# A graph layer on one core: edge loads ahead of the table stores, eight table buffers, and dense work that ends three steps sooner

**Profiler page.** How to read it: one execution, slowest core, us unless ns; L and a number is a source line. 1 busy time by engine, 2 the same in 40 slices (tenths; PEclk the granted TensorE clock), 3 DMA queues, 4 the chain that set the end, 5 groups by cost and what they waited for, 6 DMA issues and landing times.

```text
span 1349.3 us, 25797 instructions
## 1 busy us (share of the span) xinstructions
PE 1277.9 (95%) x8811; PEld 901.8 (67%) x8811; DVE 1093.3 (81%) x3730; ACT 584.2 (43%) x1123; POOL 950.6 (70%) x1005
## 2 busy tenths in 40 slices
PE   5576899999999999999999999999999999999997
PEld 2343677777777777777777777777776666666664
DVE  6098999888988888988899889897777877778752
ACT  3366545444544445444454444443333333334330
POOL 2234777777777777777777777777777777777773
PEclk8797899999999999999999999999999999999999
DMA  6536232223323234332223232342222222222221
GB/s 217 158 135 190 79 88 72 72 76 88 91 72 94 80 113 154 92 94 73 72 78 94 71 94 76 116 142 65 64 65 68 67 71 65 58 71 66 71 65 49
DMA packets 95393, 122.27 MB, mean 91 GB/s; under 512 B 20213, under 2 KB 74072, under 8 KB 95263
## 3 DMA queue, kind: packets, MB, share of 16 engines
q0 software_dynamic: 30464, 62.45, 17.6%
q1 hardware_dynamic: 63921, 57.14, 13.2%
q10 hardware_dynamic: 878, 1.02, 0.2%
HBM read 94.85 MB, written 25.68 MB: 89 GB/s over the span
## 4 chain that ended last, share of the span: by engine, by line
PE 61%; POOL 21%; issue 7%; DVE 7%; DMA 2%; ACT 1%; SPq 1%; DVEq 0%; POOLq 0%; ACTq 0%
PE ps L768 27%; POOL rows L608 20%; PE ps L752 17%; PE ps L731 9%; PE ps L790 3%; DMA message_table<-work 2%; DVE arena L1174 2%; PE ps L788 1%; DVE lhot L1188 1%; PE ps L668 1%; SPq L497 0%; ACT arena L919 0%; DVE work L1282 0%; PE ps L775 0%; PE ps L787 0%
## 5 line engine op out<-in xcount | busy, mean ns | idle before, releaser
L608 POOL DMA_INDIRECT rows<-message_table,idx x952 | 925.9, 973 | 303.3 <-issue 287.4
L919 ACT CAST arena<-ps 128x490 f16<-128x490 f32 (+2 forms) x924 | 494.5, 612 | 646.6 <-PE ps L752 644.3
L768 PE MATMUL ps<-mem,arena 128*128 128x384 bf16 x3234 | 593.2, 326 | 2.0 <-DVE mem L1287 2.0
L1174 DVE TENSOR_SCALAR arena<-iota_j,jkey 128x392 bf16<-128x392 f16 (+3 forms) x1716 | 458.4, 332 | 28.8 <-PE ps L752 27.8
L768 PEld LDWEIGHTS ps<-mem,arena 128*128 128x128 f16 x3234 | 314.1, 100 | 186.8 <-issue 5.7
L752 PE MATMUL ps<-arena,lhot 128*128 128x98 bf16 (+5 forms) x2376 | 354.3, 284 | 5.4 <-ACT arena L919 2.8
L1188 DVE TENSOR_TENSOR lhot<-ps,lkey 128x512 bf16<-128x512 f32 (+1 forms) x394 | 284.2, 721 | 0.0
L752 PEld LDWEIGHTS ps<-arena,lhot 128*128 128x128 bf16 x2376 | 207.8, 99 | 81.5 <-issue 10.3
L731 PEld LDWEIGHTS ps<-onehot,rows 128*128 128x128 f32 x1904 | 239.5, 193 | 26.8 <-DMA rows<-message_table,idx 12.6
L731 PE MATMUL ps<-onehot,rows 128*128 128x27 f32 x1904 | 237.2, 265 | 9.8 <-DMA rows<-message_table,idx 5.2
L1256 DVE TENSOR_TENSOR acc<-ps,acc 128x60 f32 (+1 forms) x370 | 80.1, 217 | 157.8 <-PE ps L731 133.3
(11 more groups left out here) (126 smaller groups left out, 466.2 us busy)
## 6 DMA issues: line engine op xcount, KB each, us to landing
rows<-message_table,idx POOLq DMA_INDIRECT x952
message_table<-work SPq DMA_DIRECT2D x49, 192.0 KB, 2.0
work<-message_table SPq DMA_DIRECT2D x21, 448.0 KB, 3.9
kept_planes<-work SPq DMA_DIRECT2D x14, 672.0 KB, 3.2
mem<-kept_planes SPq DMA_DIRECT2D x14, 672.0 KB, 4.5
own_hT<-work SPq DMA_DIRECT2D x49, 64.0 KB, 2.0
work<-own_hT SPq DMA_DIRECT2D x49, 64.0 KB
xr<-in_x_dram SPq DMA_DIRECT2D x48, 64.0 KB
```

Source lines behind the costliest of these rows:

```text
L608: pool.indirect_dma_start(out=rows[:, s % SLOTS, u, :], out_offset=None, in_=table_rows, in_offset=bass.IndirectOffsetOnAxis(ap=idx[:, gro ...
L768: m = pe.matmul(psQ[q % 2][0:BW * SL, 0:3 * D], counts[q % 2][:, c * MC + e, :], planes[:, c * MC + e, :, :].rearrange("p v d -> p (v d)") ...
L919: act.copy(counts[q % 2][:, :, a:a + n], psB[m % 3][:, 0:HB * n].rearrange("p (w h) -> p h w", w=n)).then_inc(d_count, 1)
L1174: dve.tensor_scalar(to, iota_j[:, 0:HB * D_WID[u]], float(t * JT), jkey[:, w, u:u + 1], ALU.add, ALU.is_equal)
```

**Timings so far.**

| | us |
|---|---|
| median of three runs | 1352.59 |
| lowest and highest | 1347.68, 1352.82 |
| the profiled execution | 1351.4 |
| its span | 1349.3 |
| TensorE busy | 1277.9 (95%) |
| VectorE busy | 1093.3 (81%) |
| GpSimd busy | 950.6 (70%) |
| ScalarE busy | 584.2 (43%) |

**Reference program.**

```python
h = jnp.maximum(_layernorm(x, axis=-1), 0.0)
src = h[edge_src]
parts = [relu(h)]
for t in range(3):
    msg = relu(src @ W_e[t].T + b_e[t])
    msg = where((edge_type == t)[:, None], msg, 0)
    parts.append(segment_sum(msg, edge_dst, num_segments=N))
agg = concatenate(parts, axis=1)
for t in range(3):
    o = agg @ W_n[t].T + b_n[t]
    updated = where((node_type == t)[:, None], o, updated)
return x + updated + h
```

**Modification.**

1. SyncE's order: two loads of x, then all 20 edge loads (their waits for the pads included), then the stores. The rest of x follows in six loads of four blocks behind the stores of blocks 0 to 5, and two small ones behind block 6. The loads have other shapes: the second part of the near groups is cut at 96 rows (`G16`), with the other 13 apart; the dense tiles are loaded as 48 rows (`LR`), four of them (`LEAD`) belonging to groups that are gathered anyway. GpSimd overwrites the types of these four rows with the padding value once the edges have landed, and the dense chain on VectorE waits for that (`lead_ok`).
2. Table rows have eight buffers (MN): four in `msg`, four in slots of `rows` that no gather uses yet. A ReLU waits for the store of eight blocks before.
3. VectorE takes the inverses of chunk 1 at once, and the statistics of chunk 2 whole, when all of x is there.
4. D1 is NS - 7 in place of NS - 4: dense work ends at step 231, not 234.
5. In `plan` a block that is ready after D1 may be finished in the step in which it is ready + 1 on TensorE, one sooner. In TensorE's finish, the wait for the additions stands behind the first two products.
6. In a step, VectorE makes the dense additions ahead of the group's, and the counts follow.

```diff
+MN = 8
+XB = 4
-DEVIATE = (7, 18)
+DEVIATE = (6, 18)
+LEAD = 4
-    D0, D1 = 1, NS - 4
+    D0, D1 = 1, NS - 7
...
-            fin.append(max(ready[i] + 1, fin[-1] + apart if fin else 0))
+            after = 0 if ready[i] > D1 else 1
+            fin.append(max(ready[i] + after, fin[-1] + apart if fin else 0))
...
+            def more_groups(to, e0):
+                sp.dma_start(near(to)[0:G16, 1, :], e0[P * GE:(P + G16) * GE]
+                             .rearrange("(r j) -> r j", j=GE)).then_inc(edges_in, 16)
...
+            for c in range(2):
+                load_x_rows(CUTS[c], CUTS[c + 1], c)
+            for a in arrays:
+                first_groups(*a)
             sp.wait_ge(pads, 3)
+            for a in arrays:
+                more_groups(*a)
+                dense_rows(*a)
...
+            for a in arrays:
+                last_groups(*a)
+
             for i in range(NB):
...
-                sp.dma_start(table[i * P:(i + 1) * P, :], msg[:, i % UN, :]).then_inc(tab_out[i % UN], 16)
-                for k in range(i, min(i + 1, EDGE_LOADS)):
-                    load_edges(k)
+                sp.dma_start(table[i * P:(i + 1) * P, :], msg_at(i)).then_inc(tab_out[i % MN], 16)
+                if i < X_PARTS:
+                    a = CHUNKS[1] + i * XB
+                    load_x_rows(a, min(a + XB, NF), 2)
...
+            pool.wait_ge(edges_in, 16 * EDGE_LOADS)
+            for h in range(2):
+                pool.memset(far(e_typ)[h * HALF:h * HALF + LEAD, :], PAD_TYPE).then_inc(lead_ok, 1)
...
-                pe.wait_ge(acc_add, THROUGH[READY[i]])
                 pe.matmul(to[:, 0:TD], ones[:, :], bn_all[:, :], start=True, stop=False)
                 pe.matmul(to[:, 0:TD], hT_own[:, j % 4, :], wnT[:, 0, :], start=False, stop=False)
+                pe.wait_ge(acc_add, THROUGH[READY[i]])
...
-                if i >= UN:
-                    act.wait_ge(tab_out[i % UN], 16 * (i // UN))
+                if i >= MN:
+                    act.wait_ge(tab_out[i % MN], 16 * (i // MN))
...
+                for q in adds_of(s):
+                    dense_add(q)
                 if s < NS:
                     add(s)
-                for q in adds_of(s):
-                    dense_add(q)
```

More of the change, by code:

```diff
@@ L180, in build @@
                 ADD_D.append(n)
+        if s < NS:
+            n += 1
+            ADD_S.append(n)
         THROUGH.append(n)
@@ L308, in build, with msg_at @@
         msg = work[:, 0:4 * TD].rearrange("p (s t) -> p s t", s=4)
+        more = rows[:, SB_:SLOTS, :, :].rearrange("p s u d -> p (s u d)")
+        def msg_at(i):
+            s = i % MN
+            return msg[:, s, :] if s < UN else more[:, (s - UN) * TD:(s - UN + 1) * TD]
         h = work[:, 4 * TD:4 * TD + 4 * D].rearrange("p (s d) -> p s d", s=4)
@@ L369, in build @@
         tab_msg = [sem(f"tab_msg{i}") for i in range(UN)]
-        tab_out = [sem(f"tab_out{i}") for i in range(UN)]
+        tab_out = [sem(f"tab_out{i}") for i in range(MN)]
         landed = [sem(f"landed{i}") for i in range(SLOTS)]
@@ L423, in build @@
         fb_stage = arena[:, 6 * TD:7 * TD].rearrange("p (t d) -> p t d", t=T)
-        ROWS_OUT = [16 * len(range(s, NB, UN)) for s in range(UN)]
+        ROWS_OUT = [16 * len(range(s, NB, MN)) for s in range(MN)]
         SETS = "AAAAAADDDADADDA"
@@ L459, in _, with load_x_rows @@
         def _(sp):
-            for c in range(3):
-                a, b = CUTS[c], min(CUTS[c + 1], NF)
+            def load_x_rows(a, b, c):
                 sp.dma_start(xb[:, a * D:b * D],
                              x[a * P:b * P, :].rearrange("(b p) d -> p b d", p=P)).then_inc(x_in[c], 16)
-            sp.wait_ge(xpad, 1)
-            sp.dma_start(xb[0:NR16, NF * D:NB * D], x[NF * P:NF * P + NR16, :]).then_inc(x_in[2], 16)
-            sp.dma_start(xb[NR16:NR, NF * D:NB * D], x[NF * P + NR16:N, :]).then_inc(x_in[2], 16)
@@ L495, in _ @@
+            for a in arrays:
+                first_groups(*a)
+            sp.wait_ge(pads, 3)
+            for a in arrays:
+                more_groups(*a)
+                dense_rows(*a)
+            for h in range(2):
+                sp.dma_start(e_aux[h * HALF:h * HALF + LR, :].rearrange("w (a j) -> w a j", a=2),
+                             dense_tiles(dst)[:, 0:D_AT + 1:D_AT, :]).then_inc(edges_in, 16)
+            for a in arrays:
+                last_groups(*a)
             for i in range(NB):
@@ L589, in _ @@
                       allow_small_or_imprecise_dtypes=True).then_inc(consts, 1)
+            pool.wait_ge(consts, 6)
+            pool.wait_ge(edges_in, 16 * EDGE_LOADS)
+            for h in range(2):
+                pool.memset(far(e_typ)[h * HALF:h * HALF + LEAD, :], PAD_TYPE).then_inc(lead_ok, 1)
+                pool.wait_ge(lead_ok, h + 1)
             for k in range(ZEROES):
@@ L601, in _ @@
             pool.wait_ge(turn_a, IDX + SB_)
-            for s in range(UN):
+            for s in range(MN):
                 pool.wait_ge(tab_out[s], ROWS_OUT[s])
@@ L1084, in _ @@
             chunk_stats(CUTS[1], CUTS[2])
[L1085 to L1087 removed]
             inverses(1)
[L1089 removed]
+            dve.wait_ge(x_in[2], 16 * (X_PARTS + 2))
+            chunk_stats(CUTS[2], CUTS[3])
             def parts(a, u):
```

72 lines of the change are left out of this document (32 added, 40 removed).

**Outcome.** Change in run time: -2.6%.

| | us |
|---|---|
| changed kernel, median of four runs (lowest, highest) | 1315.20 (1313.48, 1319.53) |
| kernel before, median of four runs on the same chip | 1352.70 (1347.68, 1353.11) |
| ratio, 95% interval | 0.9736 (0.9703 to 0.9769) |
| span of the profiled execution, after and before | 1311.4, 1349.3 |

The kernel became 2.6% faster: 37.5 us by the medians, 37.9 by the two spans. The forecast was 1310, with 1303 to 1324 around it.

A forecast was written before the change was run, and what follows sets the result against it. The prediction took GpSimd's gathers, 5.11 us a step, to bound the loop, with TensorE second at 5.02. From 1351.4 us it took 33 for an earlier start and 8.5 at the end, giving 1310, range 1303 to 1324.

The forecast's parts named there:

- The edge loads ahead of the stores: Front: x landed by 25.5 us, edge chain from 32.5 instead of 65.65, first gather at 82; 33 us less, bounds 24 to 36.
- The lower bound of the gain, 24: Front: least gain in us, if transfers run at 250 GB/s or stores come between and x is late by 9.
- 109 rows: Edge loads: 109 rows get one DMA engine, 96 and 48 get 16, 13 get 13, so the jams don't come back.
- Rival (a): Front gains less: x lands late or some load jams once or twice, chain at 40 to 47, 1317 to 1325; chance 0.17.
- Does the table keep up?: Message table: block 34 at 57 us, 3 us ahead of need; eight buffers take away the wait for stores.
- Dense work in 231 steps: Loop: TensorE 5.07 us a step, under GpSimd's 5.11; lag 9 to 11 at step 231, back to 1.5 at the end.
- Rival (c): Tail gives nothing: TensorE arrives 5 to 10 us late at the last group, 1315 to 1320; chance 0.10.
- Late blocks sooner: End: one finish behind the last group instead of four; 8.5 us less after allowing 1.5, bounds 3.5 to 10.
- Dense additions first: VectorE's order within a step: changes no work, priced at nothing.
- Rival (b): TensorE's clock falls in the table stage, about 20 of the 33 us lost, 1330; chance 0.05.
- The sum: Whole kernel: profiled execution of 1351.4 us less 33 at the front and 8.5 at the end, 1310.

The follow-up runs named there:

- w1_aligned: Changed kernel with the source and type arrays' dense tiles read from a 512-byte-aligned address, so the output differs from the reference: 1317.38 us in one run.
- w2_44: Changed kernel with the dense tiles loaded as 44 rows again, no lead tiles and no memset of them: 1313.81 us, ratio 0.9717 to the kernel before.
- x3_halves: Changed kernel with the dense tiles' lower partition half loaded on SyncE's queue and the upper on ScalarE's: 1313.79 us, ratio 0.9706 to the kernel before.
- y4_109: Changed kernel with one 109-row edge load again in place of 96 + 13 (three arrays), still ahead of the stores: 1337.53 us, ratio 0.9914 to the kernel before.
- x4_x_first: Changed kernel with all of x loaded ahead of the edges: 1312.68 us, ratio 0.9692 to the kernel before.
- y3_four: Changed kernel with four buffers for table rows in place of eight: 1315.53 us, ratio 0.9744 to the kernel before.
- x1_front: Changed kernel with its last three parts undone (dense work to step 234, finishes and order of additions as before): 1324.82 us, ratio 0.9797 to the kernel before.
- y1_d1: Changed kernel with only D1 as before, so dense work ends at step 234: 1323.50 us, ratio 0.9791 to the kernel before.
- z4_zero: z2_mixed with 13 of GpSimd's accumulator memsets moved ahead of its wait for the edges: 1305.22 us, ratio 0.9655 to the kernel before.
- x2_back: Kernel before with only the change's last three parts (dense work to step 231, late blocks sooner, dense additions first): 1340.80 us, ratio 0.9912.
- y2_adds_last: Changed kernel with VectorE's dense additions again behind the group's addition: 1313.88 us, ratio 0.9718 to the kernel before.
- z2_mixed: Changed kernel with all x first, then 128- and 96-row edge loads, other edge loads behind stores of blocks 0 to 7: 1309.81 us, ratio 0.9703 to before.

**Why the prediction was right, and where it was off.**

**The edge loads ahead of the stores: mechanism right, 26 in place of 33.** Two of the prediction's own signs were missed: the edge chain at 31 to 35 us (it was 39.1) and the first gather at 80 to 84 (88.6), which is 1.4 us short of the 90 past which it called itself wrong. Yet each link was there: x whole, then VectorE's statistics in 6.6 us (6.5 forecast), then the chain, then the first gather 49.5 us later (49.5 forecast, 82 - 32.5). The mis-sized term is the transfer of the bytes. I took 5.1 MB at 401 GB/s for loads of another shape. That rate wasn't even that of x alone, as the prediction has it: in this window the queue of SyncE moved 0.36 MB and that of ScalarE, with the weights, 0.44, in packets of 2 KB. The dense loads ran at 184 to 210: edges landed at 23.6 (forecast 15), the first store left at 17.7 (15.7), x was whole at 32.5 (25.5). The lower bound of the gain, 24, was worked out with 250 GB/s, a rate for which the prediction gives no row, and 26 lies just above it. The rows had a hint: in the earlier trace rows two short stretches peak at 241 and 246 GB/s, and by their bytes (some 140 KB each) each may be a 44-row load of 154 KB; I looked there only for the 20 to 31. w1_aligned, w2_44 and the packets take three other causes away (address, number of engines, size of the packets), and x3_halves speaks for the partition side without proving it: why the rate under two queues stayed near 257, and not near 329, these runs don't explain.

**109 rows.** The one disputed step, and the jams did not come back. y4_109 puts the shape back with everything else held: windows at 23 to 26 GB/s, chain 21.7 us later. Rival (a), one or two jams, would have been right had that shape stayed; with all three in front of the stores even 1317 to 1325 was too low a price for it.

**Does the table keep up?** Yes, by the forecast's margin: block 34's ReLU on ScalarE stood at 63.7, block 35's on VectorE at 67.58, after the chain. That the slack was small is what x4_x_first ran into. Eight buffers, which I had credited with taking the wait away, did so, but the wait costs nothing behind the chain (y3_four).

**Dense work in 231 steps.** GpSimd kept its pace, 5.10 us a step (5.11). TensorE's lag behind its gathers was 15.7 us at step 16 (15.8), 13.6 at step 176 (11 forecast), 9.3 at 231 (9 to 11), and 1.64 at the last group (1.5, the landing). At step 176 the lag was larger than forecast, but it fell in time. The step of 5.02 us, from which 11 was worked out, came from one trace: with D1 as before the lag there was 2.0 in that trace, but 7.7 in x1_front's and 9.0 in y1_d1's, from about the same start. Rival (c) didn't happen here; z4_zero, where gathers start 10 us sooner, is where it begins.

**Late blocks sooner.** 10.0 us in the trace against 8.5: the 1.5 us that I allowed for a TensorE coming late weren't needed. The end alone is 12.0 by medians (x2_back). The prediction credited D1 only with making room; y1_d1 shows that without it the other edits gain nothing that can be told from noise (18.6 us from the last group to the end in both).

**Dense additions first.** Nothing, as priced (y2_adds_last).

**Rival (b)** was there in a small form. After ScalarE's wait of 3.66 us TensorE had stood still, and its granted clock in the windows was 0.50, its 1.2 GHz level, from 23 to 29 us. Its cost doesn't show in the end of that stage, which the chain set: block 34's ReLU was still 3.8 us ahead of block 35's. No run takes this stretch away.

**The sum.** 1351.4 - 26.3 - 1.7 - 10.0 = 1313.4, the profiled execution's own 1313.48. The forecast's 1310 is 5 under the median of 1315.2 and 3.5 under this execution: 7 too much in the front, 1.5 too little at the end and 1.7 in the loop. The last two errors hide part of the first. That the loop's 1.7 helped is luck, as it lies inside the spread between executions.

**What to carry to other kernels.**

Before a row of loads is moved ahead, price each by its own shape, from a stretch in which that shape runs: here the number of rows set how many engines carried it (109 rows: a share of one sixteenth), and a load into one half of the partitions ran at some 200 GB/s however many engines it had. When a stage's last wait is taken away, look at who is just behind; here four holders stood within 11 us of each other (x, ScalarE's stores, the square roots' place, GpSimd's memsets), and each had to go before the next could be seen. Work dealt out evenly up to the loop's last step leaves those that need it behind the loop: ending it three steps sooner, with a rule that uses the room, was worth about 10 us here, and the loop, bound by another engine, didn't feel the denser steps.

**What the runs showed of the hardware.**

- Loads of 44 and of 48 rows into one half of the partitions run at much the same 194 to 203 and 184 to 210 GB/s (w2_44, the changed kernel), with a DMA share of 0.83 to 0.88 and of 1.16 to 1.22. The busy share of DMA engines is thus no measure of what they move; it must be read beside GB/s.
- The same loads on two queues, one for each half, ran at 189 to 301 GB/s from 11 to 21 us, 257 on average (x3_halves); on one queue the average was 198 to 214 in four kernels.
- With all sixteen engines busy, the rate was 401 GB/s with packets of 2 KB on average, 329 with 0.66 KB, and 202 with the same 0.66 KB while the half-partition loads ran (the changed kernel).
- A run of 17 memsets on GpSimd held a VectorE instruction of 0.17 us for 5.71 us, far longer than any one memset (0.52 us). A single memset seems to hold it for its own length: in the changed kernel one memset took 0.52 us from 43.00, and the same instruction of VectorE, from 43.02, took 0.52 as well:

```profile
43.00 0.52 POOL L625 MEMSET acc<- 128x512 f32 x1 [1.59 <-ACT work L891]
```

```profile
43.02 0.52 DVE L1144 TENSOR_SCALAR bound<-bound 128x3 f32<-128x3 f32 x1
```

During the 17 memsets its neighbours on VectorE, TENSOR_TENSOR and SCALAR_TENSOR_TENSOR forms, kept their 0.15 to 0.16 us (z2_mixed). The profile names no wait for this: it shows only as a duration that is too long.
